# Merged second products, rounding two units back, and norms on ScalarE in a two-block transformer tower

**Trace summary.** The page is one execution under the profiler, slowest core; times in us unless marked ns, Lnnn a source line. Parts: engine busy times, 40 slices in busy tenths (PEclk is TensorE's granted clock), DMA queues, the critical chain, the costliest instruction groups (busy, mean ns, idle before and its releaser), DMA issues.

```text
span 313.6 us, 6078 instructions
## 1 busy us (share of the span) xinstructions
PE 300.9 (96%) x2404; PEld 281.5 (90%) x2404; DVE 233.4 (74%) x491; ACT 142.7 (46%) x258; POOL 119.0 (38%) x135
## 2 busy tenths in 40 slices
PE   8989999989999999999899999889999999999995
PEld 8989988877999999997887798769999999999995
DVE  3678966786968797989835669657677877777784
ACT  5629922317233333322952232786254344535451
POOL 5061394834300838002645504000457546550200
PEclk9999999999999999999999999999999999999999
DMA  7999237002009070004047000014967777635101
GB/s 248 419 393 315 99 129 252 26 0 102 0 3 347 7 276 0 2 0 141 0 140 260 18 3 1 0 48 152 329 218 217 264 242 220 210 118 146 48 2 58
DMA packets 12268, 42.77 MB, mean 136 GB/s; under 512 B 1392, under 2 KB 2112, under 8 KB 11600
## 3 DMA queue, kind: packets, MB, share of 16 engines
q1 hardware_dynamic: 8704, 27.44, 25.6%
q0 software_dynamic: 3536, 14.95, 14.1%
HBM read 41.89 MB, written 0.49 MB: 135 GB/s over the span
## 4 chain that ended last, share of the span: by engine, by line
PE 64%; DVE 23%; ACT 5%; DMA 3%; issue 3%; POOL 1%; SPq 0%; DVEq 0%; ACTq 0%; POOLq 0%
PE ps L599 60%; DVE hid_lo L1211 5%; DVE prod L1647 4%; DVE hid L1211 4%; ACT hid_hi L1014 3%; DVE lin L1652 3%; DMA gate_bc<-values_by_rows 2%; PE ps L732 2%; DMA values_by_rows<-score_rows 1%; PE ps L763 1%; DVE hn L1253 1%; DVE stats L1223 1%; DVE hn L1211 1%; POOL rstd L459 1%; ACT gate_bc L1014 1%
## 5 line engine op out<-in xcount | busy, mean ns | idle before, releaser
L482 POOL TENSOR_TENSOR f<-f_raw,f 128x386 fp32r<-128x386 f32 (+2 forms) x76 | 76.3, 1032 | 88.3 <-DMA f<-in_ffn 42.0
L599 PE MATMUL ps<-x_hi,f 128*128 128x296 f32 x288 | 64.5, 305 | 2.9 <-ACT act L1159 1.8
L599 PE MATMUL ps<-x_rest,f 128*128 128x296 f32 x288 | 62.6, 298 | 0.0
L599 PE MATMUL ps<-f,hid_hi 128*128 128x192 f32 (+3 forms) x375 | 58.7, 290 | 0.6 <-DVE hid_lo L1211 0.6
L1211 DVE TENSOR_TENSOR hid_lo<-hid,hid_hi 128x592 fp32r<-128x592 f32 (+1 forms) x49 | 43.6, 894 | 16.2 <-ACT hid_hi L1014 15.3
L599 PEld LDWEIGHTS ps<-f,hid_hi 128*128 128x128 f32 (+1 forms) x375 | 49.3, 182 | 1.1 <-DVE hid_lo L1211 0.7
L599 PEld LDWEIGHTS ps<-x_hi,f 128*128 128x128 f32 x288 | 45.7, 189 | 4.5 <-issue 2.5
L599 PEld LDWEIGHTS ps<-x_rest,f 128*128 128x128 f32 x288 | 46.7, 188 | 0.0
L599 PE MATMUL ps<-x_lo,f 128*128 128x296 f32 x144 | 43.0, 299 | 0.0
L1112 ACT ACTIVATE hid<-ps,cl 128x296 f32<-128x296 f32 x48 | 24.3, 508 | 39.2 <-PE ps L599 32.3
L599 PE MATMUL ps<-f,hid_lo 128*128 128x192 f32 (+1 forms) x240 | 38.8, 265 | 0.0
(11 more groups left out here) (169 smaller groups left out, 520.3 us busy)
## 6 DMA issues: line engine op xcount, KB each, us to landing
f_raw<-in_ffn SPq DMA_DIRECT2D x8, 769.0 KB, 4.2
f<-in_ffn POOLq DMA_DIRECT2D x8, 769.0 KB, 4.6
f_raw<-in_ffn SPq DMA_DIRECT2D x4, 1344.0 KB, 6.2
f<-in_ffn POOLq DMA_DIRECT2D x4, 1344.0 KB, 7.5
gate_bc<-values_by_rows SPq DMA_DIRECT2D x14, 296.0 KB, 3.9
f_raw<-in_ffn SPq DMA_DIRECT2D x8, 288.0 KB, 4.6
f<-in_ffn POOLq DMA_DIRECT2D x8, 288.0 KB, 4.7
gate_bc<-values_by_rows SPq DMA_DIRECT2D x14, 148.0 KB, 4.7
```

The lines of the kernel that those rows point to most:

```text
L482: last = pool.tensor_tensor(lo[:, at:to], raw[:, at:to], hi[:, at:to].bitcast(F32), ALU.subtract)
L599: return pe.matmul(o, lhs, rhs, start=start, stop=stop, skip_group_check=True)
```

**Starting point.**

| what | value |
|---|---|
| median of 3 runs (lowest, highest) | 314.2 us (313.77, 315.96) |
| the profiled execution, its own time | 315.39 us |
| its span | 313.6 us |
| TensorE busy | 300.9 us (96%) |
| VectorE busy | 233.4 us (74%) |
| ScalarE busy | 142.7 us (46%) |
| GpSimd busy | 119.0 us (38%) |

**Computes.**

```python
h = tok(x, W_proj, b_proj)                 # patches, then a class token in front
h = h + attn0(layernorm(h))                # rotary attention, 12 heads
h = h + ffn0(layernorm(h))                 # 4 experts of 768, the best one by gate is kept
h = h + attn1(layernorm(h))                # window of 6 tokens to each side
h = h + ffn1(layernorm(h))                 # ends with x + out
# ffn0, for every expert e
hid = gelu(xt @ w1[e] + b1[e]);  out_all[e] = hid @ w2[e] + b2[e]
# ffn1: t = x * rsqrt(mean(x*x) + eps) * scale, 16 experts of 192, top 4 by softmax
u = t @ w1[e] + b1[e];  glu, lin = split(u)
hid = min(glu, 7) * sigmoid(1.702 * glu) * (clip(lin, -7, 7) + 1)
out += gate[e] * (hid @ w2[e] + b2[e])
layernorm(x) = (x - mean) / sqrt(var + eps)
```

**Patch.** Layer 1's second product is merged to 384 columns in its units 0 to 20; the columns of the weights' rest gather beside the others and are copied by ScalarE (`corr`) and added by GpSimd into `h` near the end. Its up halves rotate over five banks, then over three, and are read one half at a time. VectorE takes the rest of the hidden rows two units back, and the rows of gates are copied by VectorE instead of ScalarE. Layer 0's last three units are ordered by tile. Norms: ScalarE writes the rows, and after each attention the residual enters the projection's banks by identity products on TensorE in place of four filler products; statistics read the banks, and ScalarE copies them to `h`. Filler products are fewer in two places.

```diff
             def down1_unit(unit):
...
-                down(hid1_hi[:, slot, :], hid1_lo[:, slot, :], w[:, 0, at:at + EMBED],
-                     w[:, 1, at:at + EMBED], False, False).then_inc(down1_done, 1)
+                for t in range(TILES):
+                    mm(two_sums(t), hid1_hi[:, slot, t * P:t * P + rows_of(t)], w[:, :, at:at + EMBED], False, False)
+                for t in range(TILES):
+                    last = mm(two_sums(t)[:, 0:EMBED], hid1_lo[:, slot, t * P:t * P + rows_of(t)], w[:, 0, at:at + EMBED],
+                              False, False)
+                    if unit == UNITS * (PAIRS - 1) - 1 and t % 2:
+                        last.then_inc(sums_done, 1)
+                last.then_inc(down1_done, 1)
...
+UP_BANK = [(3, 4, 5, 6, 2)[f % 5] if f < 4 * UNITS else (5, 3, 4)[f % 3] for f in range(4 * UNITS * PAIRS)]
 SUM_BANKS = [0, 1, 6, 7, 2]
...
+            def last_downs0():
+                w, e = f0[F0_SLOT[EXPERTS0 - 1]], EXPERTS0 - 1
+                for t in range(TILES):
+                    pe.wait_ge(y0_added, TILES * e + t + 1)
+                    for u in range(units0 - SPLIT0, units0):
...
+                        for stat, part in ((hid0_hi, 0), (hid0_hi, 1), (hid0_lo, 0)):
+                            last = mm(two_sums(t)[:, 0:EMBED], stat[:, u % 4, t * P:t * P + rows_of(t)],
+                                      w[:, part, at:at + EMBED], False, u == units0 - 1 and stat is hid0_lo)
...
+            def residual_first(layer, tiles, groups_read):
+                pe.wait_ge(h_biased, layer + 1)
+                pe.wait_ge(A[layer]["o_ready"], groups_read)
+                for t in tiles:
+                    m = rows_of(t)
+                    mm(projected(t), ident[0:m, 0:m], h[0:m, t, :], t % 2 == 0, False)
...
-                stay_busy(BUSY_BEFORE_OUTPUTS, 6)
+                residual_first(layer, range(TILES - 1), len(GROUPS) - 1)
                 turn_outputs(2)
                 turn_outputs(3)
+                residual_first(layer, [TILES - 1], len(GROUPS))
...
+            def rows(stage):                                        # ScalarE
+                for t in range(TILES):
...
+                    act.activation(n[:, t, :], h[:, t, :], ACT.Identity, bias=shift[:, t:t + 1],
+                                   scale=rstd[:, t:t + 1]).then_inc(n_ready, 1)
...
+            def keep_residual(layer, banks):                        # ScalarE
+                for k in banks:
...
+                    copy(bank_of(h, k), projected_bank(k)).then_inc(h_ready, 1)
...
-                act.activation(halves(act1[:, unit % 2, :]), ps[:, 3:5, 0:HALF], ACT.Gelu_apprx_sigmoid,
-                               bias=cl[:, at:at + 1]).then_inc(act1_ready, 1)
+                for hf in range(2):
+                    act.wait_ge(glu_done, 2 * unit + hf + 1)
+                    if hf == 0:
+                        act.wait_ge(prod_ready, unit - 1)
+                    act.activation(act1[:, unit % 2, hf * HALF:(hf + 1) * HALF], up_bank(unit, 0, hf), ACT.Gelu_apprx_sigmoid,
+                                   bias=cl[:, at:at + 1]).then_inc(act1_ready, 1)
...
-            for unit in range(UNITS, UNITS * PAIRS):
-                if unit == UNITS:
-                    keep_gate(1, 1)
+            for unit in range(UNITS + 1, UNITS * PAIRS):
+                swish(unit)
                 hidden_hi(unit - 2)
-                swish(unit)
                 linear(unit)
+            for k in range(3):
...
+                copy(rows_pair(corr, k), sums_of(k, 1)).then_inc(gt_rows, 1)
             hidden_hi(UNITS * PAIRS - 2)
...
+            gate_rows()                                             # VectorE, after hidden(0)
             weigh(0)
             hidden(1)
             weigh(1)
-            hidden_lo(0)
             for unit in range(2, UNITS * PAIRS - 1):
-                hidden_lo(unit - 1)
+                hidden_lo(unit - 2)
                 hidden(unit)
                 weigh(unit)
+            hidden_lo(UNITS * PAIRS - 3)
...
+                pool.tensor_tensor(rows_pair(h, k), rows_pair(h, k), rows_pair(corr, k), ALU.add).then_inc(y_ready, 1)
...
-BUSY = [16, 5, 9, 8]
-BUSY_BEFORE_OUTPUTS = 4
+BUSY = [9, 5, 3, 8]
+PROJ_BANKS = [0, 7, 2]
```

More of the change, by code:

```diff
@@ L870, in rounded @@
                         pe.wait_ge(s0_raw, 2)
[L871 to L877, removed]
+                    mm(two_sums(t), hid0_hi[:, u % 4, t * P:t * P + rows_of(t)], w[:, :, at:at + EMBED], c == 0, False)
                 def rest(t):
                     return mm(two_sums(t)[:, 0:EMBED], hid0_lo[:, u % 4, t * P:t * P + rows_of(t)], w[:, 0, at:at + EMBED],
-                              False, u == units0 - 1 or (c == CHUNKS0 - 1 and e < EXPERTS0 - 1))
-                if c == 0 or c == CHUNKS0 - 1 or u in (units0 - SPLIT0 - 1, units0 - SPLIT0):
+                              False, c == CHUNKS0 - 1)
+                drained = c == CHUNKS0 - 1 or u == units0 - SPLIT0 - 1
+                if c == 0 or drained:
                     for t in range(TILES):
@@ L895, in down0 @@
                 last.then_inc(down0_done, 1)
-            ups0, downs0 = 0, 0
-            while downs0 < units0:
-                ahead = 3 if downs0 and downs0 % CHUNKS0 == 0 else 2
+            def last_downs0():
[3 more added lines that the diff above has]
+                    for u in range(units0 - SPLIT0, units0):
+                        at = 2 * HIDDEN0 + (u % CHUNKS0) * EMBED
+                        if t == 0:
+                            pe.wait_ge(hid0_lo_ready, u + 1)
+                        for stat, part in ((hid0_hi, 0), (hid0_hi, 1), (hid0_lo, 0)):
+                            last = mm(two_sums(t)[:, 0:EMBED], stat[:, u % 4, t * P:t * P + rows_of(t)],
+                                      w[:, part, at:at + EMBED], False, u == units0 - 1 and stat is hid0_lo)
+                    if t % 2:
+                        last.then_inc(sums_done, 1)
+                last.then_inc(down0_done, SPLIT0)
+            ups0 = 0
+            for downs0 in range(units0 - SPLIT0):
+                ahead = 3 if (downs0 and downs0 % CHUNKS0 == 0) or downs0 >= units0 - SPLIT0 - 2 else 2
                 while ups0 < min(downs0 + ahead + 1, units0):
@@ L936, in broadcast_gate, with free_up_bank, up1_unit @@
                    True, True).then_inc(bc_done, 1)
-            def up1_unit(p, col, bank, signal, between=None):
+            def free_up_bank(unit, part, hf):
+                fill = 4 * unit + 2 * part + hf
+                earlier = [f for f in range(fill) if UP_BANK[f] == UP_BANK[fill]]
+                if earlier:
+                    unit, at = divmod(earlier[-1], 4)
+                    read = lin_read if at >= 2 else glu_ready if unit < 2 else act1_ready
+                    pe.wait_ge(read, 2 * unit + at % 2 + 1)
+            def up1_unit(unit, part, signal, between=None):
+                p, u = divmod(unit, UNITS)
+                col = part * UNITS + u
                 for hf in range(2):
@@ L941, in up1_unit @@
                         between()
-                    for k, (mov, ch, part) in enumerate(features(hf * HALF, HALF)):
+                    free_up_bank(unit, part, hf)
+                    for k, (mov, ch, w) in enumerate(features(hf * HALF, HALF)):
                         at = ch * 2 * UNITS * P + col * P
-                        last = mm(ps[:, bank + hf, 0:HALF], pair_weights(p)[:, part, at:at + P], mov, k == 0, k == 4)
-                last.then_inc(signal, 1)
+                        last = mm(up_bank(unit, part, hf), pair_weights(p)[:, w, at:at + P], mov, k == 0, k == 4)
+                    last.then_inc(signal, 1)
             def down1_unit(unit):
@@ L985, in _ @@
             pe.wait_ge(down1_lo, PAIRS)
-            down1_unit(UNITS * (PAIRS - 1))
+            pe.wait_ge(hid1_lo_ready, UNITS * (PAIRS - 1) + 1)
             w = pair_weights(PAIRS - 1)
+            for t in range(TILES):
+                if t % 2 == 0:
+                    pe.wait_ge(gt_rows, 2 + t // 2 + 1)
+                for stat, part in ((hid1_hi, 0), (hid1_hi, 1), (hid1_lo, 0)):
+                    last = mm(two_sums(t)[:, 0:EMBED], stat[:, UNITS, t * P:t * P + rows_of(t)],
+                              w[:, part, UP1_N:UP1_N + EMBED], False, False)
+            last.then_inc(down1_done, 1)
             for u in range(1, UNITS):
@@ L996, in _ @@
                     for part in range(2):
[L997 to L1008, removed]
+                        mm(two_sums(t)[:, 0:EMBED], hi[:, t * P:t * P + rows_of(t)], w[:, part, at:at + EMBED], False, False)
+            pe.wait_ge(hid1_lo_ready, UNITS * PAIRS - 1)
+            for t in range(TILES):
+                if t in (0, 2):
+                    pe.wait_ge(last_lo, t // 2 + 1)
+                for u in range(1, UNITS):
+                    at = UP1_N + u * EMBED
+                    last = mm(two_sums(t)[:, 0:EMBED], hid1_lo[:, UNITS + u, t * P:t * P + rows_of(t)], w[:, 0, at:at + EMBED],
```

(56 more changed lines are left out.)

147 lines of the change are left out of this document (95 added, 52 removed).

**After the run.** The kernel now needs 1.4% less time.

| what | before | after |
|---|---|---|
| median (lowest, highest), 4 runs each | 314.06 us (313.77, 315.96) | 310.99 us (310.40, 311.04) |
| ratio after / before, 95% interval | | 0.9863 [0.9835, 0.9890] |
| profiled execution, its own time | 315.39 us | 310.94 us |
| its span | 313.6 us | 309.1 us |

The account below looks back on a forecast made before the run. TensorE was taken to bound both layers' loops. Merging 5.9 us, norms about 2, about 1 and 0.7, layer 1's start and the end 1: 10.6 us at best, less 1.4, giving 305 us, range 301 to 311.

Parts of the forecast that it names:

- 3.7 us of gain: Norms: about 2 us behind layer 0, about 1 us between first projection and layer 0, 0.7 for the third norm.
- 1 for its start and the end: The start of layer 1 and the end of the kernel together give 1 us.
- queues that bunch: Whole kernel: 1.4 us taken off the best-case sum of 10.6 us.
- TensorE bounds the loops, so products taken away come off the end.: Both layers' loops: TensorE works 57.09 of 58 us and all of 51; removed products shorten the kernel unless another engine is slower.
- Merging saves 0.056 us a product, 5.9 us in 21 units.: Layer 1, 21 of 24 units: ten 192-column products become five of 384, saving 0.28 us a unit, 5.9 us.
- VectorE will follow, since rounding two units back takes its wait away.: Layer 1's loop: without the 0.71 us wait, VectorE's 3.5 to 3.8 us a unit fit under TensorE's new 4.1.
- Additions and rows leave VectorE's queue, about 1 us between the first projection and layer 0.: From 66.30 to 71.81 us, bank additions and norm rows leave VectorE's queue: about 1 us gained.
- Sums by tile hide 2 us of the norm behind layer 0, where TensorE fills for 5.8 us.: After layer 0, 141.25 to 147.06 us: most of the norm runs under the last products, about 2 us gained.
- Identity products replace fillers, for free.: Projections after attention: identity products take the fillers' place; no cost was given.
- Third norm 0.7.: The third norm of this kind, ahead of layer 1, should give 0.7 us.
- The way to the slower side: Halved evacuations and three up banks lose 0.4 us in each of 24 units: 318 us; slower by over 1% 0.07.

Follow-up runs that it names:

- layer 1's part alone: The kernel before with only the change's hunks in layer 1's feed-forward net, norms and layer 0 as before: 309.27 us, ratio 0.9812.

**Why the prediction was right on the direction and wrong on the size.**

The forecast was 305 us, 9 less than before, and 301 to 311. The median came out at 310.99 us against 314.06: faster by 1.4% (ratio 0.9863, interval 0.9835 to 0.9890), at the very edge of the range.

The main cause of the gain is layer 1's feed-forward net, whose stage went from 117.93 to 111.82 us. The gain is a third of what was forecast by the medians and half by the spans, and what is missing lies in the norms: the forecast had 3.7 us of gain there, and the three stages that hold them took 175.06 us instead of 172.79, a loss of 2.3. The main cause of that loss is that the norms' rows were moved to ScalarE: with those rows alone put back on VectorE the three stages took 173.09 us and the kernel 308.39 us (ratio 0.9793, interval 0.9769 to 0.9818). Even so the stages were no shorter than before, so the 3.7 us did not come from the other parts of the change to the norms either. For layer 1 the forecast had 6.9 us (5.9 for merging, 1 for its start and the end), and it took 1.4 off the whole for queues that bunch; layer 1 gave 6.1. The 0.7 us at the start lie within what the start varies by with the same code (22.88 and 23.33 us).

Point by point:

- *TensorE bounds the loops, so products taken away come off the end.* Right for layer 1: TensorE was busy 57.09 of 58 us before and 58.00 after, and the unit went from 4.44 to 4.14 us.
- *Merging saves 0.056 us a product, 5.9 us in 21 units.* Mechanism right, size too high. With only the merged products split again, layer 1 took 115.75 us instead of 111.82: merging is worth 3.9 us, 0.22 us a unit by the starts of the products instead of 0.28 (0.20 by the length of a unit). The merged product's 0.17 us was right (0.83 for five). Ten split products take 1.10 us, not 1.13, and the five lo products behind merged ones 0.59 us instead of 0.54, which the sum left out.
- *VectorE will follow, since rounding two units back takes its wait away.* Right, but it was treated as a condition with no term of its own, and most of layer 1's gain hangs on it. With only the order of ScalarE and VectorE in that loop put back, the kernel took 315.93 us (before in the same session: 315.37) and layer 1 was 5.1 us longer: some 3 us at the start, where ScalarE's rounding stood ahead of an activation that was ready and TensorE waited 2.63 us for it, and 0.10 us a unit in the loop. The loop before had been held by this ring between ScalarE and VectorE as well as by TensorE: TensorE was idle for only 0.91 of 58 us, but the 4.44 us of a unit were 0.1 above the 4.34 of the same products under the new order, with halves and banks as in the change. Each alone brought little: merging without the order 1.0 us of the 6.1 in layer 1's stage (116.92), the order without merging 2.2 (115.75). The 2.2 us of layer 1 that merging doesn't explain belong to the order, the halves and the banks; these were not told apart.
- *Additions and rows leave VectorE's queue, about 1 us between the first projection and layer 0.* This is the main step that failed. It counted what left VectorE and put what arrived on ScalarE at nothing. The rows lie on the path in whichever queue they are, and there they cost more: two rows 0.98 us on ScalarE, 0.67 on VectorE; in front of them VectorE still computes a shift, and behind them ScalarE's own rounding copies queue up. The stage grew by 0.62 us; with the rows on VectorE it was 48.60 us, 0.33 shorter than before. The Trainium skill, "ScalarE: Activation LUTs", section "Rules for kernel authors", sends add and mul to VectorE and argues with bf16; these float32 rows agree in direction.
- *Sums by tile hide 2 us of the norm behind layer 0, where TensorE fills for 5.8 us.* This failed too. TensorE's fillers took 2.9 of the 5.8 us; behind them it turned finished rows and waited. With layer 0's last units back in order by unit, that stage was 76.02 us against 76.25: the order by tile shortened the time between layer 0's last product and the attention by 1.0 us, and that last product ended 1.2 us later. The norm's end is serial: from GpSimd's power to the attention's first product it took 0.97 us before, 1.90 us with ScalarE's row, and 0.97 us again with VectorE's. Work pulled ahead of the power doesn't shorten what stands behind it.
- *Identity products replace fillers, for free.* Wrong in place, small in time. The fillers had run for the most part during TensorE's wait for VectorE's output. The identity products, eight instructions in 1.54 us, start behind such a wait (185.62 us). With the identity products undone, and with them the statistics from the banks and ScalarE's copies, the second attention was 0.66 us shorter, the first 0.17 and layer 0 0.33 longer, and the whole kernel 310.27 us, no different within the intervals.
- *Third norm 0.7.* Wrong. From VectorE's first step behind the projection to layer 1's first product the norm ahead of layer 1 took 7.35 us before and 7.62 in the change, and the stage around it grew by 0.65 us. A row that ScalarE writes there waited 1.03 us behind ScalarE's own copy of the last residual bank.
- *The way to the slower side: fixed costs of ScalarE's halves and three up banks reach TensorE's path.* Not in the loop, where TensorE no longer waits at all. It was the same cost in another place that hurt, ScalarE's short instructions on the norms' path. The 318 us don't come out of the forecast's own terms either: 314.2 + 24 x 0.4 - 3.7 is 320.1.

What stays open: layer 1's part alone took 309.27 us (ratio 0.9812, interval 0.9782 to 0.9842), and the full change with VectorE's rows 308.39 us; whether the remaining parts of the norms (statistics from the banks, order by tile, identity products) are worth anything together can't be said from these intervals. Behind the start the spans are 284.7 and 284.9 us, which shows no gain from them.

**What to carry to other kernels.**

When work moves from one queue to another on a serial path, write down the whole path again with the new engine's durations and what already stands in its queue; relief of the old engine counts only where that engine bounds the stage, and a copy that has time can still hold up a step queued behind it that has none. A loop in which the bounding engine is 98% busy can still be held by a ring between two others: here merging products brought 3.9 us with that ring reordered, and without it the whole rebuilt layer only 1.0. Fillers are not free places for real work if the work needs an input that the fillers didn't wait for.

**What the runs showed of the hardware that was not expected.**

A filler that goes may cost clock in the next stretch. In the profiled execution before, the granted clock was 1.00 throughout. In the changed kernel, the stretch of the norm behind layer 0 and the attention's start (windows):

```profile
142.00:148.00 6.00, 4.27 (x31) 3.14 (x30) 4.05 (x18) 3.56 (x9) 1.79 (x3) 0.98 0.55 186
148.00:157.70 9.70, 9.63 (x70) 9.49 (x71) 8.08 (x22) 8.49 (x14) 3.89 (x2) 0.84 0.00 0
```

With TensorE busy 4.27 of the 6 us ahead, its clock then came out at 0.84 on the mean, a mix of 2.4 GHz (1.00) and 1.2. In the same norm before, with more fillers, TensorE had been busy 5.29 of 6 us. The two kernels that have nine fillers behind layer 0, the one before and the one with layer 1's part alone, kept 1.00; the change and all five variants of it, which have three, show 0.50 to 0.83 from 148 to 153 us. No run puts back these fillers alone. At 0.84 the attention's opening took no longer than before (9.70 and 9.72 us; ScalarE is busy 8.49 of them). In the kernel with the merged products split again the clock was 0.71 from 148 to 158 us, with the same code ahead of layer 1 as the change, and the second attention was 1.17 us longer.

A rounding copy of 128x592 on VectorE, 0.46 us a little later in the same loop (82.15 us), took 2.10 us while GpSimd worked beside it, on the weights' rests and then on clearing `hn` (timeline):

```profile
77.47 2.10 DVE L1630 CAST hid_hi<-hid 128x592 fp32r<-128x592 f32 x1
```

In the kernel before, the same copy took 1.23 us beside the same work of GpSimd, which began 3.25 us after the stage's start there and 1.97 us after it in the change. TensorE waited 0.8 us for VectorE right behind it in the change. What in GpSimd's work holds the copy up was not tested.

A product of 192 columns with its own weight load advanced every 0.110 us, and one of 384 every 0.166, so half as many products of twice the columns save a quarter of the time and not half. The Trainium skill, "TensorE: Matmul & The Clock Gate", section "LDWEIGHTS (loading the stationary operand)", gives a load of 128 columns 128 / 1.2 = 107 ns; the 0.108 to 0.110 us step of the narrow products agrees with it. That the load sets this step was not tested.
